# Expert outputs added to their tokens in memory inside the expert stage, in place of gathers by the stages behind it

## What was changed

A row in `xs` grows from 256 to 292 words: the token's normalized channels, its weights for all 32 experts, and its number. The routing stage no longer sorts the weights by choice. In the expert stage ScalarE multiplies a slot's output by the weight column of the slot's expert while it copies it out of PSUM, and GpSimd adds the 128 rows to the tokens' rows of one of two accumulators in memory; slots alternate between them, and each addition waits for the one two slots before. Both attention stages clear the accumulators of the mixture of experts that follows. The second attention adds each accumulator to `x_res` with plain accumulating transfers, and a `finish` stage reads the last two accumulators, adds and stores. Loads of `xs` go through 14 buffers instead of 4 and wait for the addition 14 slots before. TensorE and ScalarE take their register values four at a time.

```diff
+XW = D + E + 4
+NSUM = 2
 # attention
-            def gather(q, i):
-                for m in range(TOPK * i, TOPK * (i + 1)):
...
-                    nc.gpsimd.indirect_dma_start(yg[m % NY][:], None, ys_dram,
-                                                 bass.IndirectOffsetOnAxis(ap=idx[:, i, m % TOPK:m % TOPK + 1], axis=0)
-                                                 ).then_inc(got[m % NY], 16)
+            def clear(n):
+                for total in cleared:
+                    nc.gpsimd.dma_start(total[bass.ds(n * L, L), :].rearrange("(t p) d -> p t d", p=P),
+                                        zrows[:].unsqueeze(1).broadcast_to([P, TB, D])).then_inc(clear_out, 16)
+            def collect(q, i):
+                wait_alone(pool, owed_in, 16 * (NSUM * q + i))
+                nc.gpsimd.dma_start(x_res[:, bass.ds(q * TB, TB), :],
+                                    owed[i][bass.ds(q * L, L), :].rearrange("(t p) d -> p t d", p=P),
+                                    accum_op=ALU.add).then_inc(owed_in, 16)
...
 # experts, SyncE
-                wait_alone(sp, xT_mm, s_ - NB + 1)
-                sp.dma_start(xt[q % NB][:], xs_dram[bass.ds(row, P), :]).then_inc(x_in[q % NB], 16)
-                sp.dma_start(ys_dram[bass.ds(s_ * P, P), :], y[q % NB][:]).then_inc(y_out[q % NB], 16)
+                wait_alone(sp, y_out[(q - NX) % NB], summed(q - NX, j))
+                sp.dma_start(xt[q % NX][:], xs_dram[bass.ds(row, P), :]).then_inc(x_in[q % NX], 16)
 # experts, GpSimd
+            def add_rows(s_, q, j):
+                wait_alone(pool, y_ready, s_ + 1)
+                wait_alone(pool, y_out[(q - NSUM) % NB], summed(q - NSUM, j))
+                token = xt[q % NX][:, D + E:D + E + 1].bitcast(U32)
+                nc.gpsimd.indirect_dma_start(totals[q % NSUM], bass.IndirectOffsetOnAxis(ap=token, axis=0),
+                                             y[q % NB][:], None, compute_op=ALU.add).then_inc(y_out[q % NB], 16)
 # experts, TensorE and ScalarE: registers
-                ws = to_registers(nc, mybir.EngineType.PE, rows[0:1, 0, bass.ds(j * U - back, U + back)])
+            if q % QUAD or q >= U:
+                return
+            back = QUAD if q == 0 and not first else 0
+            held[q + QUAD - back:q + 2 * QUAD] = to_registers(nc, engine,
+                                                              rows[0:1, w, bass.ds(j * U + q - back, QUAD + back)])
 # experts, ScalarE
-                nc.scalar.copy(y[q % NB][:], by[q % 2][:]).then_inc(y_ready, 1)
+                nc.scalar.activation(y[q % NB][:], by[q % 2][:], ACT.Copy,
+                                     scale=xt[q % NX][:, bass.ds(column, 1)]).then_inc(y_ready, 1)
-def combine(nc, sem, tag, x_res, ys_dram, idx_all, w_all, out_dram):
...
+def finish(nc, sem, x_res, totals, out_dram):
...
+            for q in range(B):
+                for i in range(NSUM):
+                    sp.dma_start(part[q][i][:], rows(totals[i], q)).then_inc(part_in[q], 16)
...
+                    nc.vector.tensor_tensor(x, part[q][i][:], x, ALU.add).then_inc(added, 1)
...
+                act.dma_start(rows(out_dram, q), x_res[:, q * TB:(q + 1) * TB, :]).then_inc(stored, 16)
```

More of the change, by code:

```diff
@@ L47 @@
 XROWS = E * CAP + P
-YROWS = NSLOT * P
+XW = D + E + 4
+NSUM = 2
+SROWS = B * L + P
 def wait(eng, sem, value):
@@ L291, in attention @@
         maxed = m_ready if decayed else p1_max
[L292 to L300, removed]
+        zrows = sb("zrows", [P, D])
+        zrows_set = s("zrows_set")
+        clear_out = s("clear_out")
+        if owed:
+            owed_in = s("owed_in")
         if begin:
@@ L459, in place_v @@
                                       ).then_inc(v_ready, 1)
-            def gather(q, i):
-                for m in range(TOPK * i, TOPK * (i + 1)):
-                    if m == 0:
-                        wait_alone(pool, idx_ready, q + 1)
-                    wait_alone(pool, y_added, NADD * q + m - NY + 1)
-                    nc.gpsimd.indirect_dma_start(yg[m % NY][:], None, ys_dram,
-                                                 bass.IndirectOffsetOnAxis(ap=idx[:, i, m % TOPK:m % TOPK + 1], axis=0)
-                                                 ).then_inc(got[m % NY], 16)
-            if chosen:
-                for i in range(TB):
-                    gather(0, i)
+            def clear(n):
[7 more added lines that the diff above has]
+                                    accum_op=ALU.add).then_inc(owed_in, 16)
+            if owed:
+                for i in range(NSUM):
+                    collect(0, i)
             roots(0)
-            if chosen:
-                for i in range(TB):
-                    gather(1, i)
+            if owed:
+                for i in range(NSUM):
+                    collect(1, i)
             for g in range(G - 1):
                 place_v(0, g)
+            nc.gpsimd.memset(zrows[:], 0.0).then_inc(zrows_set, 1)
+            pool.wait_ge(zrows_set, 1)
+            for total in cleared:
+                nc.gpsimd.dma_start(total[B * L:SROWS, :], zrows[:]).then_inc(clear_out, 16)
             def round_(n, more):
@@ L483, in round_ @@
                 for g in range(G):
-                    if more and chosen:
-                        gather(n + 2, g)
+                    if more and owed and g < NSUM:
+                        collect(n + 2, g)
                     if g == 0:
@@ L495, in _ @@
             place_v(B - 1, G - 1)
+            clear(B - 1)
+            pool.wait_ge(clear_out, 16 * NSUM * (B + 1))
         @block.tensor
@@ L791, in _ @@
         def _(dve):
-            def rows(q):
-                nc.vector.tensor_copy(idx[:], idx_all[:, bass.ds(q * TB, TB), :]).then_inc(idx_ready, 1)
             def x_tile(t):
                 return x_res[:, bass.ds(t, 1), :].rearrange("p a d -> p (a d)")
[L799 to L807, removed]
             def variances(n):
-                if chosen:
-                    dve.wait_ge(y_added, NADD * (n + 1))
+                if owed:
+                    dve.wait_ge(owed_in, 16 * NSUM * (n + 1))
                 for i in range(TB):
@@ L930, in _ @@
             nc.vector.nop().then_inc(x_added, 1)
[L932 to L935, removed]
             stage(ring_start, -1, "ln", 0)
@@ L947, in _, with round_ @@
             split_max(ring_start, -1, 4)
-            if chosen:
-                for m in range(NADD):
-                    add_chosen(1, m)
             for i in range(HG * TB):
                 maximum(ring_start, -1, 5, i)
-            def round_(n, first, last, more=False):
+            def round_(n, first, last):
                 ring = rings[first, last]
@@ L965, in round_ @@
                             stage(ring, n, name, r)
[L966 to L975, removed]
+            round_(0, True, False)
+            with dve.Fori(1, B - 1) as n:
+                round_(n, False, False)
             round_(B - 1, False, True)
@@ L990, with route @@
 WE = DC * 2 * FI + D
-def route(nc, sem, tag, x_res, ident, gate_w, gate_b, tab, xs_dram, run, row_all, w_all,
-          w_exp, gu_dram, dn_dram, wsg_dram, wsd_dram, zrow, rows, shift):
+def route(nc, sem, tag, x_res, ident, gate_w, gate_b, tab, xs_dram, run,
+          w_exp, gu_dram, dn_dram, wsg_dram, wsd_dram, zrow, rows):
     with ExitStack() as ctx:
@@ L1018, in route @@
         ve, rstd, mhalf = sb("rve", [P, TB]), sb("rrstd", [P, TB]), sb("rmhalf", [P, TB])
-        xn = [sb(f"rxn{i}", [P, TB, D]) for i in range(2)]
+        xn = [sb(f"rxn{i}", [P, TB, XW]) for i in range(2)]
+        tok = sb("rtok", [P, T + 1])
         xT = sb("rxT", [P, DC, L])
@@ L1091, in _ @@
             sp.dma_start(sidx[:], tab["sidx"]).then_inc(loaded, 16)
+            sp.dma_start(tok[:], tab["tok"]).then_inc(loaded, 16)
             w_of = w_exp[:].rearrange("p (e n) -> p e n", e=E)
@@ L1137, in _ @@
         def _(pe):
-            pe.wait_ge(loaded, 112)
+            pe.wait_ge(loaded, 128)
             pe.wait_ge(cast, 1)
@@ L1197, in _ @@
             pe.wait_ge(cols_ready, 1)
-            for w in range(2):
+            for w in range(3):
                 for q in range(TQ):
-                    mm = nc.tensor.transpose(bank_x[w][0:1, q * TP:(q + 1) * TP], cols[0:TP, w, q:q + 1],
+                    at = (w // 2 * TQ + q) * TP
+                    mm = nc.tensor.transpose(bank_x[w % 2][0:1, at:at + TP], cols[0:TP, w, q:q + 1],
                                              ident[0:TP, 0:TP])
@@ L1223, in _ @@
             act.wait_ge(rows_mm, 1)
-            for w in range(2):
+            for w in range(3):
                 cp = nc.scalar.copy(rows[0:1, w, :].rearrange("p (j q) -> p j q", q=TQ),
-                                    bank_x[w][0:1, 0:NSLOT].rearrange("p (q j) -> p j q", q=TQ))
+                                    bank_x[w % 2][0:1, w // 2 * NSLOT:w // 2 * NSLOT + NSLOT
+                                                  ].rearrange("p (q j) -> p j q", q=TQ))
```

(180 more changed lines are left out.)

45 lines of the change are left out of this document (23 added, 22 removed).

## The computation

```python
x = x + attn_a(layernorm(x));  x = x + ffn(layernorm(x))
x = x + attn_b(layernorm(x));  x = x + ffn(layernorm(x))

def ffn(x):                       # 32 experts, 6 chosen for each token
    scores = sigmoid(x @ gate.T)
    topk_idx = six best experts of the four best groups
    tw = 2.5 * scores[topk_idx] / sum(scores[topk_idx])
    routed = sum over the 6 of tw * (silu(x @ G[e].T) * (x @ U[e].T)) @ dn[e].T
    return routed + shared_expert(x)
```

## Baseline

| | us |
|---|---|
| median of 3 runs | 3306.68 |
| lowest to highest | 3300.94 to 3314.25 |
| profiled execution, its own time | 3301.5 |
| span of the profile | 3299.4 |
| TensorE matmul busy | 2417.3 |
| VectorE busy | 1712.4 |
| ScalarE busy | 1183.6 |
| GpSimd busy | 896.1 |

### One profiled run, no edit

One profiled execution on the slowest core, in us unless ns is written; L12 is line 12 of the kernel. 1 busy time (PEld: TensorE's weight loads), 2 busy tenths in 40 slices (PEclk: granted clock), 3 DMA queues, 4 the chain that ended last, 5 costly groups with the idle time before them and its releaser, 6 DMA issues. The chain is left out here.

```text
span 3299.4 us, 56795 instructions
## 1 busy us (share of the span) xinstructions
PE 2417.3 (73%) x13692; PEld 1584.4 (48%) x13693; DVE 1712.4 (52%) x6411; ACT 1183.6 (36%) x2436; POOL 896.1 (27%) x1000
## 2 busy tenths in 40 slices
PE   5899999756559999338988898889666489998000
PEld 3455555434358778214544444445344267877000
DVE  4556566466524444445665576556365434444344
ACT  2343333300035555304544454445300045655000
POOL 0000000067770000322221222100077750000776
PEclk7899999877679999659989899899876689999555
DMA  6333433352344444454454455442432444544444
GB/s 165 85 98 100 100 93 90 94 189 101 130 135 147 146 155 152 115 133 119 123 115 116 111 119 126 112 108 62 141 135 99 150 131 148 155 147 136 119 120 115
DMA packets 301273, 407.22 MB, mean 123 GB/s; under 512 B 43608, under 2 KB 209896, under 8 KB 301112
## 3 DMA queue, kind: packets, MB, share of 16 engines
q1 hardware_dynamic: 264256, 304.83, 33.2%
q0 software_dynamic: 36864, 100.71, 10.0%
HBM read 231.57 MB, written 173.89 MB: 123 GB/s over the span
## 5 line engine op out<-in xcount | busy, mean ns | idle before, releaser
L1520 PE MATMUL ebg<-w_exp,exT 128*128 x1792 | 474.3, 388 | 37.7 <-issue 37.7
L743 ACT ACTIVATE pt_b<-s_b,sfac_b 128x512 f32<-128x512 f32 (+3 forms) x512 | 379.3, 791 | 298.3 <-PE s_b L566 286.4
L868 DVE CUSTOM_DVE_ANT_0 r_b<-r_b,dwin_b 128x512 f32<-128x512 f32 x512 | 343.6, 716 | 245.2 <-PE r_b L543 233.6
L1117 POOL DMA_INDIRECT xs<-rxn,idx x384 | 371.7, 968 | 166.0 <-issue 113.4
L1520 PEld LDWEIGHTS ebg<-w_exp,exT 128*128 128x128 f32 x1792 | 327.8, 193 | 111.7 <-issue 58.1
L1605 DVE COPY ehT<-ebh 128x128 f32<-128x128 f32 x448 | 130.7, 292 | 416.7 <-PE ebh L1527 416.7
L868 DVE CUSTOM_DVE_ANT_0 r_a<-r_a,cwin_a 128x128 f32<-128x128 f32 (+3 forms) x512 | 238.6, 516 | 176.6 <-PE r_a L543 153.0
L467 POOL DMA_INDIRECT yg_b<-ys,cidx_b x192 | 184.6, 962 | 452.3 <-DVE x_res L806 419.0
L543 PE MATMUL r_b<-kst_b,qst_b 96*128 96x512 f32 x512 | 199.8, 473 | 130.3 <-DMA kst_b<-qk 91.5
L1654 POOL DMA_INDIRECT cyg<-ys,cidx x192 | 183.8, 957 | 409.1 <-DVE cidx L1661 356.7
L563 PE MATMUL s_b<-qst_b,kst_b 104*128 104x128 f32 (+3 forms) x1024 | 280.2, 368 | 12.2 <-ACT pt_b L743 11.1
(11 more groups left out here) (209 smaller groups left out, 3800.3 us busy)
## 6 DMA issues: line engine op xcount, KB each, us to landing
ext<-xs SPq DMA_DIRECT2D x448, 128.0 KB, 2.0
ys<-ey SPq DMA_DIRECT2D x448, 128.0 KB, 1.8
qst_b<-qk SPq DMA_DIRECT2D x128, 256.0 KB, 6.4
qst_a<-qk SPq DMA_DIRECT2D x64, 256.0 KB, 4.9
kst_a<-qk SPq DMA_DIRECT2D x64, 256.0 KB, 5.4
w_exp<-in_gu SPq DMA_DIRECT2D x4, 4096.0 KB
qk<-hi_b SPq DMA_DIRECT2D x64, 256.0 KB
kst_b<-qk SPq DMA_DIRECT2D x64, 256.0 KB, 7.5
```

Of the source, the lines that this page charges most:

```text
L743: nc.scalar.activation(pt[d % 2][pair][:, :, q0:q1], sbank[pair][:, :, q0:q1], ACT.Exp, scale=sfac[:, f, kb:kb + 1] if decayed else 1.0).t ...
L868: nc.vector.tensor_tensor_reduce(out=bank[:, 0:cols], in0=bank[:, 0:cols], in1=other, scale=1.0, scalar=LOW, op0=ALU.mult if decayed else ...
L1117: nc.gpsimd.indirect_dma_start(xs_dram, bass.IndirectOffsetOnAxis(ap=idx[p][:, i, k:k + 1], axis=0), xn[p][:, i, :], None).then_inc(sent[p ...
L1520: mm = nc.tensor.matmul(bg[q % 2][:, :], xT[q % 2][:, c, :], w_exp[:, bass.ds(w + c * 2 * FI, 2 * FI)], start=c == 0, stop=c == DC - 1)
```

## On the chip

The edit cost 1.7% of the run time.

The changed kernel takes 3364.65 us (median of 4, 3363.88 to 3374.51) against 3310.47 us before (median of 4): a ratio of 1.017, with a 95% interval of 1.0149 to 1.0191. It is slower by 1.7%.

What follows compares the result with a forecast made beforehand. Six successive stages, each bounded by its own engine: GpSimd's gathers bound the closing combination, TensorE the expert stages, scatters routing. 3307 - 170 - 35 - 5 + 110 gave about 3205 us, range 3065 to 3400 us.

Steps and rivals of the forecast that it cites:

- the rival: Expert stage, from the experiments: registers loaded four at a time hold up TensorE and ScalarE; no chance was given.
- The step that failed: Expert stage: waiting for the addition two slots before makes a 3.7 us loop, 1.85 us a slot, 50 us a stage.
- an allowance: Expert stage: time beyond a plain scatter's 2.4 us for reading the destination, the wait and GpSimd's start, giving 3.7 us.
- The pace it was set against: Expert stages: TensorE sets the pace at 1.63 us a slot, 365 us for 224 slots.
- 10 for registers: Expert stages: with registers loaded four at a time, the 37.7 us idle ahead of up matmuls may grow by 10 us.
- The closing stage: End of kernel: plain reads of 8.4 MB and a 4.2 MB store replace gathers, 76 us, so about 170 us go.
- The second attention: Second attention stage: two accumulating loads replace gathers, about 35 us less, and VectorE's later additions count 5 us.
- Its start: Second attention: first root after about 12 us instead of 41, next block's 24 gathers gone, together about 35 us less.
- the rounds: Second attention: VectorE's additions between later rounds mostly have slack, so removing them counts only 5 us.
- The other side: Expert stages: a 5.2 us addition loop gives 2.6 us a slot, 435 us lost, about 3540 us; slower had chance 0.23.
- the forecast's 100 us of advantage: Whole kernel: from 3307 us to about 3205 us, with 0.72 given to faster by over 0.5%.

## Review

### Why the prediction was wrong

**The main cause.** The kernel became slower because each addition in memory is waited for by the addition two slots later, and that loop is slower than TensorE. It takes 4.83 us for two slots, 2.42 us a slot, where the stage had run at 1.74. This is shown: with four accumulators instead of two, and nothing else of the stage changed, it ran at 1.85 us a slot and the kernel took 3103.5 us instead of 3364.7 (it left out half of the sums; clearing and reading them would put back some 75 us, by an estimate from the stages' own rows); with a plain write in place of the addition, which leaves out the sums, it ran at 1.86 us a slot and took 3087.7 us. With the registers loaded for 28 slots at a time instead of four, which was the rival, it took 3361.5 us.

**The step that failed** is the forecast's size of this loop. It started from the right mechanism ("each slot's addition must wait until the one two before it has landed") and took 3.7 us for the loop, from a plain scatter's 2.4 us of landing and an allowance. Measured were 4.83 us. The landing alone took 3.8 us in the median (3.7 at least, 5.8 at most); the remaining 1 us is what is left of the average loop, for the end of GpSimd's wait, its next issue and the longer landings. Two parts were missing: the addition keeps GpSimd for 1.56 us against 0.96 for a plain write, and its landing is longer by some 0.8 us beyond that (3.8 against the scatter's 2.4). The allowance was used up before either: with plain writes at the same distance the loop already took 3.73 us on average, just what the forecast gave the addition. The Trainium skill's page "DMA: Bandwidth & Descriptors", section "Anatomy of one DMA — SWDGE (gpsimd) path", puts a transfer that GpSimd issues at about 2.0 us plus bytes over 436 GB/s, which as an estimate gives 2.3 us for these 128 KB; the routing stage's scatter, at 2.4, agrees, but the addition, at 3.8, doesn't follow it, and the measurement decides.

**The pace it was set against** was also too fast. The forecast read 1.63 us between two neighbouring slots; over the whole stage it was 1.74, since a group of 28 slots began with a pause for registers. TensorE's timeline before the change, the up matmuls of two neighbouring slots at such a place, 4.24 us apart (the bracket is TensorE's idle time before the second, in which it waited for nothing that the profile shows):

```profile
1134.92 1.05 PE L1520 MATMUL ebg<-w_exp,exT 128*128 x4
...
1139.16 1.17 PE L1520 MATMUL ebg<-w_exp,exT 128*128 x4 [2.43 <-issue]
```

That left 0.22 us by which the loop was to exceed the pace; it exceeded it by 0.67. For both stages 100 us were forecast for this and 10 for registers; the two mixtures lost 336. Of those 303 are the slower slots, about 27 the landing of the last additions before each barrier (20 us a stage against 6 or 7), which the forecast didn't count, and the rest is routing. What registers cost by themselves was not measured; beside the loop they cost next to nothing, since loading 28 at a time brought 3364.7 us only to 3361.5.

**The closing stage** was right in mechanism and too small: some 170 us were to go, and 211 went. The forecast read the new stage's transfers at the 165 GB/s of the profile's first slice, but that slice shows what the kernel asked for then, not what the engines can do. The new stage moved its 12.6 MB in 38.8 us, at 324 GB/s and with the DMA engines 95% busy.

**The second attention** gave 77 us where 40 were forecast. Its start gave 46, against the 35 that the forecast gave it: 21 up to the first root, 25 more up to the second (104.8 us apart before, 79.8 after), where TensorE had stood 33.4 us in one wait for VectorE, itself waiting for gathers. The remaining 31 came from the rounds, for which 5 were counted since VectorE "mostly" had slack; yet the rounds, one for each sequence, went from about 114 us to 106 to 109. VectorE was busy for 58% of the stage, and that did not mean that its additions were off the path in every wait; no run removed the additions or the gathers alone, so which of them held the rounds is argued and not shown.

**The first attention** was taken as unchanged and became 14.4 us longer. Clearing the accumulators costs something there: with twice the clearing the stage took 686.8 us instead of 656.7, and TensorE's wait for keys from memory rose from 38.5 to 60.1 us. But how much of the 14.4 is clearing stays open. In runs that left this stage as it is in the changed kernel it took 645.0 us at a mean granted clock of 0.93, the clock of before, and 661.3 and 661.7 at 0.90.

**The other side** was named: a loop of 5.2 us was to give 3540 us. The real loop of 4.83 us came close to that condition, and the larger savings elsewhere kept the time to 3365. That the time lies within the range is luck: with a loop of 4.83 us and its other terms as they stood, the forecast's sum would have come to some 3460 us, above the range, and the closing stage and the second attention gave 78 us more than counted. The sign was wrong, because the forecast's 100 us of advantage hung on one unmeasured latency, of which 1.1 us more is 0.57 us a slot, or 250 us over 448 slots.

**Dropping the wait** is no way out. The Trainium skill's page "DMA: Bandwidth & Descriptors", section "Rules for kernel authors", says that an accumulating transfer reads its destination and writes it later, so that another write in between is lost. No run here tried it without the wait.

### What to carry to other kernels

An operation that is new to a kernel and closes a loop should be priced as the whole loop (issue, landing, end of the wait, next issue), divided by how many are in flight, and compared with the pace of the whole stage and not with one good stretch. Where no row shows the operation itself, say how much slower than the pace the loop may be before the gain is gone: by the forecast's own terms (210 us saved, 10 for registers, 448 slots) it was 0.45 us a slot, and the loop was slower by 0.67. A deeper rotation is the first remedy to price for such a loop, and its own issue rate and the DMA engines' busy share tell how far it can go.

### What the runs showed of the hardware

An addition in memory by an indirect transfer is much dearer than a plain write of the same rows. GpSimd makes it in 1.56 us against 0.96, and it lands 3.8 us after issue in the median; a plain scatter of the routing stage landed after 2.4. The DMA queues of the run with four accumulators and of the run with plain writes, between 1000 and 1300 us (packets, MB, share of the 16 engines' time), the additions first, show the load on the engines:

```profile
q0 software_dynamic: 23166, 21.10, 60.3%
```

```profile
q0 software_dynamic: 7615, 20.85, 18.8%
```

Some 21 MB keep the engines 3.2 times as long when they are added. At 1.86 us a slot, with the loads of 128 rows beside them, the engines were 93% busy: with additions of this size they are nearly the limit themselves. Whether a longer rotation (it would also need more than the four output buffers) with a cheaper issue could go below 1.86 us a slot was not tried.
